# Rotation tables loaded ahead of v's weight blocks, and the last retention step shared out anew between VectorE and GpSimd

**Profile.** One profiled execution on the slowest core, in us unless ns is written; L12 is line 12 of the kernel. 1 busy time (PEld: TensorE's weight loads), 2 busy tenths in 40 slices (PEclk: granted clock), 3 DMA queues, 4 the chain that ended last, 5 costly groups with the idle time before them and its releaser, 6 DMA issues. The chain is left out here.

```text
span 286.2 us, 7286 instructions
## 1 busy us (share of the span) xinstructions
PE 269.1 (94%) x2379; PEld 247.8 (87%) x2379; DVE 227.5 (79%) x808; ACT 161.6 (56%) x391; POOL 167.7 (59%) x174
## 2 busy tenths in 40 slices
PE   7989999999999999999999999999997789899990
PEld 7768878999998999899998999998897689899990
DVE  4698879998878696879688788878698882899990
ACT  3851585477349725962685467439717647566630
POOL 3383626853995298349727971995087358244552
PEclk9999999999999999999999999999999979999998
DMA  6999999999970001000100000010055414443100
GB/s 199 333 378 353 387 384 386 383 388 376 427 284 2 0 2 38 2 0 0 38 0 0 19 19 1 2 39 2 0 187 166 153 39 123 125 122 101 45 22 0
DMA packets 21085, 39.53 MB, mean 138 GB/s; under 512 B 2481, under 2 KB 8756, under 8 KB 20672
## 3 DMA queue, kind: packets, MB, share of 16 engines
q1 hardware_dynamic: 19552, 35.95, 36.5%
q0 software_dynamic: 1504, 3.22, 3.2%
HBM read 17.70 MB, written 21.92 MB: 138 GB/s over the span
## 5 line engine op out<-in xcount | busy, mean ns | idle before, releaser
L390 POOL TENSOR_TENSOR yT<-yT,sg 128x512 f32<-128x512 f32 x26 | 33.5, 1314 | 45.8 <-ACT yT L558 37.4
L539 ACT ACTIVATE z<-bankU,small 128x128 f32<-128x128 f32 x124 | 45.6, 489 | 25.5 <-POOL small L379 25.5
L374 POOL TENSOR_TENSOR small<-small,half_row 128x8 f32<-128x8 f32 (+2 forms) x28 | 39.1, 1396 | 23.6 <-DVE small L1100 9.2
L558 ACT ACTIVATE yT<-bankU,gn 128x256 f32<-128x256 f32 x64 | 30.1, 575 | 13.3 <-PE bankU L766 13.3
L1097 DVE BATCH_NORM_STATS2 st_u<-bankU 128x6 f32<-128x128 f32 x128 | 26.9, 283 | 7.3 <-PE bankU L829 7.2
L829 PE MATMUL bankU<-v_sb,prob 128*128 128x128 f32 x256 | 32.6, 281 | 0.0
L829 PEld LDWEIGHTS bankU<-v_sb,prob 128*128 128x128 f32 x256 | 29.9, 191 | 1.8
L502 POOL DMA_INDIRECT out<-sg,w_raw x18 | 17.5, 970 | 19.2 <-DVE sg L1435 18.9
L808 PE MATMUL bankA<-wo,yT 128*128 128x128 f32 x224 | 26.2, 275 | 0.0
L808 PEld LDWEIGHTS bankA<-wo,yT 128*128 128x128 f32 x224 | 25.6, 192 | 0.0
L384 POOL TENSOR_TENSOR rot_q<-rot_q,rot_sin 128x512 f32<-128x512 f32 x16 | 20.9, 1309 | 5.9 <-DVE rot_sin L1091 5.9
(11 more groups left out here) (248 smaller groups left out, 763.0 us busy)
## 6 DMA issues: line engine op xcount, KB each, us to landing
bucket<-fill SPq DMA_DIRECT2D x8, 2112.0 KB, 20.8
w<-in_w SPq DMA_DIRECT2D x2, 2048.0 KB, 18.5
w_raw<-bucket SPq DMA_DIRECT2D x23, 132.0 KB, 2.2
cst<-in_w SPq DMA_DIRECT2D x10, 256.0 KB, 3.3
w_raw<-in_wqkvg SPq DMA_DIRECT2D x6, 256.0 KB, 5.3
cst<-in_constants SPq DMA_DIRECT2D x1, 1536.0 KB, 10.4
bucket<-fill SPq DMA_DIRECT2D x1, 924.0 KB, 19.2
x_all<-in_x SPq DMA_DIRECT2D x2, 384.0 KB, 7.7
```

The source lines that it names most:

```text
L374: return pool.tensor_tensor(out_ap, in_ap, half_row[:, 0:in_ap.shape[1]], ALU.pow)
L390: pool.tensor_tensor(y, y, sg[:, ds(n % 2, 1), 2 * j:2 * j + 2, :].rearrange("p a h n -> p (a h n)"), ALU.mult).then_inc(y_done, 1)
L539: a = act.activation(z[:, b, h * V:(h + 1) * V], bankU[b][h % 2][:, (h // 2) * V:(h // 2 + 1) * V], ACT.Identity, scale=rs_u[:, b, h:h + 1 ...
L558: a = act.activation(yT[:, h, :], bankU[j // 2][j % 2][:, (h % 2) * 256:(h % 2) * 256 + 256], ACT.Identity, scale=gn[:, 0, h:h + 1], bias= ...
```

**Old kernel.**

| | value |
|---|---|
| Time, median of 3 runs | 287.54 us (287.03 to 287.74) |
| The profiled execution's own time | 288.01 us |
| Its span in the trace | 286.2 us |
| TensorE (PE) busy | 269.1 us, 94% |
| VectorE (DVE) busy | 227.5 us, 79% |
| GpSimd (POOL) busy | 167.7 us, 59% |
| ScalarE (ACT) busy | 161.6 us, 56% |
| Granted TensorE clock, mean | 0.989 |

**Task.**

```python
def retention(x, Wq, Wk, Wv, Wg, Wo, gn_weight, gn_bias):    # x already layer-normalised
    q, k, v = heads(x @ Wq.T), heads(x @ Wk.T), heads(x @ Wv.T)   # 8 heads, 64 / 64 / 128 wide
    g = x @ Wg.T
    q, k = rotary(q), rotary(k)                              # x * cos + rot(x) * sin
    scores = einsum('bhtd,bhsd->bhts', q, k) * D ** -0.5 * decay   # causal, gamma_h ** (t - s)
    o = einsum('bhts,bhsv->bhtv', scores, v)
    o = (o - mean(o)) * rsqrt(var(o) + EPS) * gn_weight + gn_bias  # over each head's 128
    return (o * silu(g)) @ Wo.T

def moe(x, centroids, ln_g, ln_b, W1, b1, W2, b2):
    e = argmax(x @ centroids.T)                              # one expert of 8 for each token
    xn = layernorm(x) * ln_g[e] + ln_b[e]
    return x + relu(xn @ W1[e] + b1[e]) @ W2[e] + b2[e]      # 128 -> 512 -> 128

x = x + retention(layernorm(x), ...)
x = x + moe(layernorm(x), ...)
```

**Modification.** Start of the kernel: the tables for q (cosine and sine) and for k (the same, times each head's decay) are laid out chunk by chunk. Chunk 0's part is loaded in two transfers after the fourth of six weight blocks, ahead of v's two blocks. Before, the tables followed the sixth block in three transfers. The other chunks' tables for q come later.

Last step: chunk 6's third gate moves from VectorE to GpSimd. GpSimd sends the rows of chunk 5 to `bucket` after its three reciprocal roots and not ahead of them. Chunk 6's rows and places get buffers of their own, so neither waits for chunk 5's scatter, nor chunk 7's for chunk 6's. The early tiles' residual rows are all added after the last scatter. On TensorE the early transposes move behind chunk 7's x2 transpose; on ScalarE their evictions move behind chunk 7's logits.

```diff
@@ sync
+                elif i == 3:
+                    first = slice(C_ROT.start, C_ROT.start + ROT)
+                    sp.dma_start(cst[:, first], const_in[:, first]).then_inc(c_in[0], 16)
+                    load_keys_table(0, 1, c_in[0])
+            rest = slice(C_ROT.start + ROT, C_EPS.stop)
+            sp.dma_start(cst[:, rest], const_in[:, rest]).then_inc(k_in[0], 16)
-            sp.dma_start(cst[:, P:C_KCOS.start], const_in[:, P:C_KCOS.start]).then_inc(c_in[0], 16)
-            load_keys_table(0, 1, c_in[0])
...
@@ gpsimd, last_step
-                for j in range(2):
+                for j in range(3):
                     gate(n - 1, j)
+                rstd_heads(n, 0)
+                rstd_heads(n, 1)
+                rstd_tokens(n - 1)
                 pool.wait_ge(fill_in[n - 2], 16)
                 rows_ready(n - 2)
                 to_bucket()
-                rstd_heads(n, 0)
-                rstd_heads(n, 1)
-                rstd_tokens(n - 1)
-                for a in range(3):
-                    early_rows(a)
-                add_rows(n - 1, True)
+                add_rows(n - 1, None, rows_6)
                 pool.wait_ge(fill_in[n - 1], 16)
                 rows_ready(n - 1)
-                to_bucket()
+                to_bucket(rows_6, to_row_6, pay_out_6)
                 rstd_tokens(n)
-                add_rows(n, True)
+                add_rows(n, n - 1)
                 pool.wait_ge(fill_in[n], 32)
                 rows_ready(n)
                 to_bucket()
-                for a in range(3, EARLY):
+                for a in range(EARLY):
                     early_rows(a)
@@ scalar, last_step
+                copy_x2(n, bankB)
+                copy_logits(n, bankB)
                 for a in range(4):
                     early_input(a, experts[a])
-                copy_x2(n, bankB)
-                copy_logits(n, bankB)
                 early_hidden(0, experts[0])
@@ tensor, last_step
-                pe.wait_ge(y_dve, 2)
-                project_out(n - 1, 2)
+                pe.wait_ge(y_dve, 1)
+                project_out(n - 1, 3)
...
-                spare_matmuls(2)
-                for a in range(4):
-                    early_turn(a)
+                spare_matmuls(4)
                 turn_z(n, n - 1, False)
                 rank_tokens(n - 1, bankA)
                 for j in range(4):
                     mm = project_out_pair(n, j)
                 mm.then_inc(wo_mm, 1)
+                spare_matmuls(2)
                 pe.wait_ge(lg_done, n)
                 turn_x2(n, bankB)
+                for a in range(2):
+                    early_turn(a)
                 logits(n, bankB)
+                for a in range(2, 4):
+                    early_turn(a)
...
-                spare_matmuls(4)
@@ vector, last_step
                 mask_scores(n, range(3, 4))
-                gate(n - 1, 2)
                 gate(n - 1, 3)
                 head_stats(n, 0)
                 head_stats(n, 1)
                 add_residual(n - 1)
                 token_stats(n - 1)
                 normalise_heads(n, 1, range(1, H, 2))
+                normalise_tokens(n - 1)
                 choose(n - 1)
                 gate(n, 0)
-                normalise_tokens(n - 1)
                 gate(n, 1)
-                scale_rows(n - 1, True)
+                scale_rows(n - 1, None, rows_6)
                 gate(n, 2)
                 gate(n, 3)
-                place_tokens(n - 1, bankA, True)
+                place_tokens(n - 1, bankA, place=to_row_6)
...
-                scale_rows(n, True)
-                place_tokens(n, bankA, True)
+                scale_rows(n, n - 1)
+                place_tokens(n, bankA, n - 1)
```

More of the change, by code:

```diff
@@ L48 @@
 C_ID = _col(P)
-C_COS = _col(NC * D)
-C_SIN = _col(NC * D)
+ROT = 2 * D
+KEY = 3 * H * D // 2
+C_ROT = _col(NC * ROT)
 C_EPS = _col(NC * H)
-C_KCOS = _col(NC * H * D // 2)
-C_KSIN = _col(NC * H * D)
+C_KEY = _col(NC * KEY)
 C_MASK = _col(P)
@@ L73, in constants @@
     sin = np.concatenate([-np.sin(ang), np.sin(ang)], 1)
-    c[:, C_COS] = cos.reshape(NC, P, D).transpose(1, 0, 2).reshape(P, -1)
-    c[:, C_SIN] = sin.reshape(NC, P, D).transpose(1, 0, 2).reshape(P, -1)
+    c[:, C_ROT] = np.concatenate([cos, sin], 1).reshape(NC, P, ROT).transpose(1, 0, 2).reshape(P, -1)
     gamma = 1.0 - 2.0 ** (-5.0 - np.arange(H, dtype=np.float64))
@@ L79, in constants @@
     c[:, C_EPS] = (D * EPS * rise * rise).reshape(P, -1)
-    for cols, table in ((C_KCOS, cos[:, 0:D // 2]), (C_KSIN, sin)):
-        table = table.astype(np.float64).reshape(NC, P, 1, -1).transpose(1, 0, 2, 3)
-        c[:, cols] = (rise[:, :, :, None] * table).reshape(P, -1)
+    keys = [(rise[:, :, :, None] * table.astype(np.float64).reshape(NC, P, 1, -1).transpose(1, 0, 2, 3)).reshape(P, NC, -1)
+            for table in (cos[:, 0:D // 2], sin)]
+    c[:, C_KEY] = np.concatenate(keys, 2).reshape(P, -1)
     c[:, C_MASK] = i[None, :] >= i[:, None]
@@ L172, in preln_retention_moe_kernel @@
         to_row = sb("to_row", [P, B], U32)
+        to_row_6 = sb("to_row_6", [P, B], U32)
+        rows_6 = rot_k[:, :, :, :].rearrange("p a b n -> p (a b n)")[:, 0:B * ROW].rearrange("p (b n) -> p b n", b=B)
         plan = rot_sin[0:1, :, :].rearrange("p a n -> p (a n)")
@@ L194, in preln_retention_moe_kernel @@
         b1_cur = sb("b1_cur", [P, RING, FC])
-        early_w = cst[:, C_KCOS.start:C_KCOS.start + 2 * EARLY * F].rearrange("p (i a n) -> p i a n", i=2, a=EARLY)
+        early_w = cst[:, C_KEY.start:C_KEY.start + 2 * EARLY * F].rearrange("p (i a n) -> p i a n", i=2, a=EARLY)
         early_xT = state[:, :, :].rearrange("p b n -> p (b n)")[:, 0:EARLY * P].rearrange("p (a t) -> p a t", a=EARLY)
@@ L204, in preln_retention_moe_kernel @@
         ident = cst[:, C_ID]
[L205 to L208, removed]
+        rot_t = cst[:, C_ROT].rearrange("p (n d) -> p n d", n=NC)
+        cos_t, sin_t = rot_t[:, :, 0:D], rot_t[:, :, D:ROT]
+        key_t = cst[:, C_KEY].rearrange("p (n m) -> p n m", n=NC)
+        kcos_t = key_t[:, :, 0:H * D // 2].rearrange("p n (h d) -> p n h d", h=H)
+        ksin_t = key_t[:, :, H * D // 2:KEY]
         eps_t = cst[:, C_EPS].rearrange("p (n h) -> p n h", n=NC)
@@ L252, in preln_retention_moe_kernel @@
         pay_out = [sem(f"pay_out{b}") for b in range(B)]
+        pay_out_6 = [sem(f"pay_out_6{b}") for b in range(B)]
         dve = sem("dve_chain")
@@ L284, in load_keys_table @@
             def load_keys_table(n0, n1, done):
[L286 to L289, removed]
+                cols = slice(C_KEY.start + n0 * KEY, C_KEY.start + n1 * KEY)
+                sp.dma_start(cst[:, cols], const_in[:, cols]).then_inc(done, 16)
             x_rows = x_in.rearrange("b (n p) d -> p b n d", p=P)
@@ L345, in _ @@
             for b in range(B):
-                sp.wait_ge(pay_out[b], 16 * NC)
+                sp.wait_ge(pay_out_6[b], 16)
+                sp.wait_ge(pay_out[b], 16 * (NC - 1))
             for g in range(EARLY, SLOTS):
@@ L391, in gate, with name_rows @@
                                    ALU.mult).then_inc(y_done, 1)
-            def name_rows(n):
-                pool.tensor_copy(rows[:, :, 2 * HID:2 * HID + 1].rearrange("p b c -> p (b c)").bitcast(U32),
+            def name_rows(n, buf=rows):
+                pool.tensor_copy(buf[:, :, 2 * HID:2 * HID + 1].rearrange("p b c -> p (b c)").bitcast(U32),
                                  cst[:, C_TOK][:, ds(n * B, B)]).then_inc(id_done, 1)
@@ L403, in rows_ready, with to_bucket @@
                 pool.wait_ge(to_row_done, n + 1)
-            def to_bucket():
+            def to_bucket(buf=rows, at=to_row, done=pay_out):
                 for b in range(B):
-                    pool.indirect_dma_start(out=bucket, in_=rows[:, b, :], in_offset=None,
-                                            out_offset=bass.IndirectOffsetOnAxis(ap=to_row[:, b:b + 1], axis=0),
-                                            bounds_check=last_row, oob_is_err=False).then_inc(pay_out[b], 16)
+                    pool.indirect_dma_start(out=bucket, in_=buf[:, b, :], in_offset=None,
+                                            out_offset=bass.IndirectOffsetOnAxis(ap=at[:, b:b + 1], axis=0),
+                                            bounds_check=last_row, oob_is_err=False).then_inc(done[b], 16)
             def rstd_tokens(n):
@@ L415, in rstd_tokens, with add_rows @@
                 rstd(rs_zz, ve_z).then_inc(z_rstd, 1)
-            def add_rows(n, stored):
+            def add_rows(n, stored, buf=rows):
                 if stored:
                     for b in range(B):
-                        pool.wait_ge(pay_out[b], 16 * n)
-                name_rows(n)
+                        pool.wait_ge(pay_out[b], 16 * stored)
+                name_rows(n, buf)
                 pool.wait_ge(z2_done, n + 1)
-                pool.tensor_tensor(rows[:, :, 0:HID], x2[:, :, :], z2[:, :, :], ALU.add).then_inc(rs_done, 1)
```

(25 more changed lines are left out.)

**Effect.** The edit saved 1.1% of the run time.

The changed kernel took 284.88 us (median of 4, 284.75 to 285.08) and the kernel before 287.28 us (median of 4, 286.88 to 287.74). The medians differ by 2.4 us, a ratio of 0.9916. The ratio on record is a separate estimate and not the quotient of the two medians: 0.9886, 95% interval 0.9843 to 0.9929. By both the kernel became faster. 285.4 us was forecast. The profiled execution of the change is a 284.88 us one, with a span of 283.0 us. It is set against a profiled execution of before that was slower than its median (288.01 us, span 286.2), so the two traces differ by 3.2 us where the medians differ by 2.4.

A forecast was written before the change was run, and what follows sets the result against it. The prediction took VectorE's 1.63 us wait for tables at the start and its 2.51 us on two chunk 6 gates in the last step as bounds. Sum: 287.54 - 1.1 - 1.0 = 285.4 us, range 283.9 to 287.0 us.

The forecast's parts named there:

- The start: Kernel start: with tables loaded ahead of v's blocks, the first rotation starts at about 11.8 us instead of 12.91, saving 1.1 us.
- the rotations hold it: Kernel start: v's blocks land an estimated 1 us later, but rotations hold their products, so nothing was charged.
- the whole gain is carried to the end: From the first rotation onward: the following steps are a chain, expected to carry the 1.1 us to the end.
- The last step's term: Last step: one chunk 6 gate moves to GpSimd and waits shorten; last scatter and plan come 1.0 us earlier.
- the last gates: End of the last step: the final gates end at about 225.4 us instead of 226.3.
- normalising the tokens: Last step: this work leaves the space between the last gates, helping them end at about 225.4 us, not 226.3.
- the earlier choice of expert: Last step: choosing starts sooner, helping the last gates end at about 225.4 us instead of 226.3.
- The wait of 0.43 us for chunk 6's scatter: Last step: chunk 7's rows no longer wait for chunk 6's scatter, losing a wait of 0.43 us.
- the last scatter and the plan: End of the last step: both were expected 1.0 us earlier, the second term of the sum.
- the chain that the forecast named: Last step to late tiles: the last scatter and the plan carry the gain, both 1.0 us earlier.
- The clock: TensorE's granted clock, 0.57 in one fully busy stretch: a shorter or longer stretch moves the time up to 1.5 us either way.
- The forecast's slow case: Last step: early rows land 2 us late, TensorE stalls before chunk 7's logits, low clock grows 1.5 us; time 288.9 us.

**Why the prediction was right, and where its path was not.**

The forecast was 2.1 us, a time of 285.4: 1.1 us from tables that arrive before the first product, and 1.0 us from a shorter last step. Measured were 2.4 us, 287.28 to 284.88. The cause is three effects. Two are shorter paths, worth about 1 us at the start and 0.6 to 0.7 us in the last step. The third is TensorE's clock, which in the kernel before falls to half speed near the end in most executions and in the changed one in fewer. At a like clock the paths are worth 1.5 to 1.75 us, so they are the larger part. The two paths together are less than the 2.1 us that were forecast, and the clock, which had no term in the sum, made up for it and more: that the time came out 0.5 us from the forecast is in part luck.

**The start was right.** VectorE's first rotation waited 1.63 us for its tables, until 12.91 us, and now waits 0.57 us for TensorE's product, until 11.59 us. Part of the 1.32 us between the traces is not the tables: VectorE's work ahead of it already stood 0.26 us earlier, which leaves 1.06. v's weight blocks came later and ScalarE waited 1.02 us for them, but v's last product was copied 1.2 us earlier all the same, because the rotations hold it, as forecast. With this part of the change alone the median fell from 288.10 to 287.41 us (the interval of the ratio includes 1), and by 0.8 to 1.2 us among executions of a like clock. In its trace 0.67 of the 1.09 us were left at the last step, so that the whole gain is carried to the end is not shown; beside the kernel with only the last step changed, the whole change is 0.9 us faster at the full clock (284.99 and 285.87 us).

**The last step's term was too large: 0.6 us where 1.0 was forecast.** From VectorE's first gate of chunk 6 to chunk 7's residual it took 19.14 to 19.16 us in all three kernels with the old last step, and 18.53 to 18.56 us with the new one. The step that was mis-sized is the last gates, forecast to end at 225.4 us and not at 226.3, 0.9 us sooner. Against the shift that came from the start they ended 0.6 us sooner. Chunk 7's first two gates took 2.29 us together where they had taken 0.69 us each, because GpSimd now adds chunk 6's rows at that moment (221.02 to 222.22 us). Before, the same addition met the scaling of chunk 6's rows, which took 1.01 us there and 0.59 us now. So of the 1.0 us that the gates lost, 0.4 came back, and what is left is as much as normalising the tokens (0.6 us) was to free: that part of the forecast brought nothing, and only the earlier choice of expert did. The Trainium skill, "SBUF — State Buffer", in its terms, says of the port pair that VectorE and GpSimd share that it is "held for the full instruction — the loser **fully blocks**"; the trace agrees in kind, with a gate of 0.69 us alone and 2.29 us for two beside GpSimd's addition. With chunk 6's third gate back on VectorE the addition fell on other operations, and the same two gates took 1.29 us. Even so that kernel's stretch was 0.43 us longer, so the gate's move is the larger part of the 0.6. The wait of 0.43 us for chunk 6's scatter went as forecast, but freed nothing: GpSimd's addition behind it then waited for VectorE, 1.18 us where it had waited 0.74.

**The path to the end was the wrong one in the kernel before.** The forecast let the last scatter and the plan carry the gain, both 1.0 us sooner. The last scatter did come 2.17 us earlier, 0.97 of it in the last step. The plan was ready at 236.6 us before and 235.6 after, which is less than the 1.20 us that came from the start. The late tiles moved by 3.2 us. They begin behind the last early tile's sum, which VectorE's program places ahead of them: in both traces the first late tile starts 1.1 us after that sum begins (243.02 and 244.15 us before, 239.83 and 240.94 after). Their rows had been there before: loaded from 238.91 us in 2.2 us, and taken by TensorE at 243.71. Both chains hang on chunk 7's residual, so the 0.6 us came through all the same; the clock's part came through because the early tiles bind.

With the clock held they bind by little or not at all. With filler matmuls that held the clock in the kernel before, the rows landed at about 241.9 us, 0.8 us behind the start of the last early sum, and the first late tile started 1.36 us behind the start of that sum, 0.2 us more than in the other traces. In the change they are loaded from 236.76 us in 2.1 us, and TensorE takes them at 239.63, some 0.8 us after they landed. So the chain that the forecast named is the next to bind. From VectorE's first gate of chunk 6 to the first late tile it took 35.45 us before, 34.17 with those fillers and 33.44 in the change: 1.28 us for the clock and 0.73 for the last step.

**The clock was named as an uncertainty and left out of the sum.** Before, TensorE was busy 3.0 of the 5 us from 227 to 232 (its idle came in pieces of up to 0.82 us), and the granted clock was then 0.50 from about 232.1 to 235.6 us, though TensorE was by then fully busy. The early tiles took 15.17 us from chunk 7's residual; at the full clock they take 13.67 to 13.80. Filler matmuls, put where TensorE stood still in the kernel before (with one wait that guards their bank, and nothing else), brought the median from 288.10 to 286.56 us, kept the full clock in 10 of 10 executions, and shortened no other path. The forecast took up to 1.5 us either way for the clock, which is the right size. The Trainium skill, "TensorE: Matmul & The Clock Gate", section "What's actually happening", has a clock gate with two levels, half and full, set by how busy TensorE has recently been; these windows agree, with 0.50 and 1.00.

How much of the 2.4 us the clock gave depends on how often it fell in the executions compared. The four executions behind the 284.88 us all had a mean clock of 0.993 or more; for the four behind 287.28 us no clock is on record. In a larger set the kernel before kept the full clock in 12 of 46 executions and the change in 7 of 10. Run side by side, the change is 1.5 us faster at the full clock (medians 284.99 and 286.48 us; with all 12 such executions of before, 286.74, it is 1.75), and 3.15 us over all executions (285.10 against 288.25). So an estimate for the clock's share of the 2.4 us is 0.6 to 0.9 us: what is left when the 1.5 to 1.75 us at a like clock are taken off. "Full clock" is here a mean of 0.992 or more over the span.

**What was feared did not come.** The forecast's slow case, 288.9 us, was that the early rows land 2 us after TensorE wants them. Scattering chunk 5's rows after the roots made their loads 7 to 8 us later, and TensorE transposed the first two at 226.91 us, right behind chunk 7's x2, without standing still for them. Ahead of the first early tile's first layer, at 229.20 us, it did stand still for 0.77 us, until ScalarE had moved the transposed rows. Before, it had no such wait. The stretch from chunk 7's residual to the last early sum is 0.1 us longer than with the fillers in the kernel before (13.80 and 13.67 us).

**Open.** Why the change keeps the clock more often is not settled. Without its six filler matmuls the full clock still held in 6 of 10 executions and the median was the same (285.08 against 285.10 us), so they are not the reason. The early transposes now stand between 226.9 and 228.4 us; their place was not tested by itself. With the last step changed alone the full clock held in 4 of 9 executions, with chunk 6's third gate back on VectorE in 2 of 10, and with the start changed alone in none of 10. What the buffers of chunk 6 and the new order on VectorE are worth by themselves was not tested either.

**What to carry to other kernels.**

Before carrying a gain to the end, look for what the next stage really waits for last. Here it was the end of work put in to fill time (the early tiles), not the data that the stage reads; but with the clock held the data came 0.2 us too late, so look at the second-last wait too. Where TensorE's idle comes in small pieces ahead of a stretch that binds, look at the granted clock in windows of 1 us and over many executions: seven matmuls that nobody reads took 1.5 us off the median. And compare executions at a like clock, or the clock's share is credited to the change.

**What was not expected of the hardware.**

- The clock fell after pieces of idle of 0.82 us and less, with TensorE busy 60% of 5 us, and the half speed came when the engine was already full again: 7 matmuls in a microsecond where 29 fit in three.
- Where it falls moves. With the changed last step it fell at 242 to 246 us in two traces, behind the pause between early and late tiles. In one of them the stretch from the last early sum to the end took 44.3 us, where the change took 43.2.
- Executions of the kernel before spread over 286.15 to 290.27 us, and the mean granted clock parts them: median 286.74 us at 0.992 or above (12), 288.41 us below (34).
- VectorE's last two small operations of the plan took 0.50 and 0.62 us in the change and 0.17 us each before. They stood beside the second half of GpSimd's last scatter and its residual additions, which the change had moved there. Beside that scatter alone, before, the second of them took 0.17 us, so what stretched the first is not shown. They delayed the plan by 0.8 us, at no cost that shows: the late rows' loads wait for the last scatter as well, and SyncE still had 0.2 us to wait for it after the plan.
